# Reordering the q, k, v projection: turns between products, expert rows asked for earlier, high parts ahead of rotations

### What does this kernel compute?

```python
def _layernorm(x, axis=-1, eps=1e-05):
    m = jnp.mean(x, axis=axis, keepdims=True)
    v = jnp.var(x, axis=axis, keepdims=True)
    return (x - m) / jnp.sqrt(v + eps)
...
    q = (x @ Wq).reshape(b, n, N_HEADS, HEAD_DIM)
    k, v = jnp.split(ctx @ Wkv, 2, axis=-1)
...
    q = apply_axial_rope(q, pos_map)
    k = apply_axial_rope(k, ctx_pos_map)
...
x = x + _L0_xattn_ref(_layernorm(x), ctx_1024, ...)
x = x + _L0_ffn_ref(_layernorm(x), ...)          # top 2 of 8 experts
x = x + _L1_xattn_ref(_layernorm(x), ctx_1024, fside_BxSx2_0, fside_BxSx2_0, ...)
x = x + _L1_ffn_ref(x, ...)
```

### What does the change do?

The loads of expert rows of batch 0 go ahead of the weights and the context; those of later batches are asked for as ring places come free, two batches ahead. TensorE's turns are put between products, `combine` is cut by tiles and put between rotations, and ScalarE takes high parts of normed tokens ahead of high parts of rotations. The arithmetic stays.

```diff
@@ -1393,15 +1393,16 @@
                         sp.dma_start(to[:, at:at + SIDE, :], fp32(qk[:, n % RING, r, part, :])).then_inc(qk_out[n % RING], DMA)
 
             sp.dma_start(pos[:], pos_dram).then_inc(pos_in, DMA)
+            load_y(0)
+            load_y(1)
             sp.dma_start(wkv_raw, io["L1_xattn_Wkv"].rearrange("(k p) n -> p k n", p=P)).then_inc(wkv_in, DMA)
+            load_y(2)
+            load_y(3)
             load_context(0)
-            for i in range(TPB):
-                load_y(i)
             sp.dma_start(wq_raw, io["L1_xattn_Wq"].rearrange("(k p) n -> p k n", p=P)).then_inc(wq_in, DMA)
+            for t in range(TPB):
+                load_y(TPB + t)
             for b in range(B):
-                if b + 1 < B:
-                    for t in range(TPB):
-                        load_y((b + 1) * TPB + t)
                 if b:
                     store_pair(pair_of(b - 1, 3))
                 if b == B - 1:
@@ -1413,7 +1414,13 @@
                 store_pair(pair_of(b, 0))
                 if b + 1 < B:
                     load_context(b + 1)
+                if b + 2 < B:
+                    load_y((b + 2) * TPB)
+                    load_y((b + 2) * TPB + 1)
                 store_pair(pair_of(b, 1))
+                if b + 2 < B:
+                    load_y((b + 2) * TPB + 2)
+                    load_y((b + 2) * TPB + 3)
                 store_pair(pair_of(b, 2))
             store_pair(pair_of(B - 1, 3))
             for i in range(RING):
@@ -1474,20 +1481,28 @@
 
             tables(0)
             for b in range(B):
+                keys(b, 0)
                 if b:
-                    for t in range(TPB):
-                        normed(b, t)
-                keys(b, 0)
+                    normed(b, 2)
+                    normed(b, 3)
                 keys(b, 1)
-                for t in range(TPB):
-                    values(b, t)
                 if b == 0:
-                    for t in range(TPB):
-                        normed(b, t)
+                    normed(b, 0)
+                    normed(b, 1)
+                values(b, 0)
+                values(b, 1)
+                if b == 0:
+                    normed(b, 2)
+                    normed(b, 3)
+                values(b, 2)
+                values(b, 3)
                 queries(b, 0)
                 if b + 1 < B:
                     tables(b + 1)
                 queries(b, 1)
+                if b + 1 < B:
+                    normed(b + 1, 0)
+                    normed(b + 1, 1)
 
         @block.scalar
         def _(act):
@@ -1556,25 +1571,33 @@
                     nc.scalar.activation(wq[:, HI, k, q], raw_columns(wq_raw, k, 0)[:, q], ACT.Copy).then_inc(w_hi, 1)
             normalise(0)
             for b in range(B):
+                normed_hi(b, 0)
+                normed_hi(b, 1)
                 if b:
-                    for t in range(TPB):
-                        normed_hi(b, t)
+                    rotated_hi(pair_of(b - 1, 2))
+                else:
+                    copy_v(b, 0)
+                    copy_v(b, 1)
+                normed_hi(b, 2)
+                normed_hi(b, 3)
+                if b:
                     rotated_hi(pair_of(b - 1, 3))
-                copy_v(b, 0)
-                copy_v(b, 1)
+                    copy_v(b, 0)
+                    copy_v(b, 1)
+                else:
+                    copy_v(b, 2)
+                    copy_v(b, 3)
                 rotated_hi(pair_of(b, 0))
                 if b + 1 < B:
                     widen(b + 1)
-                copy_v(b, 2)
-                copy_v(b, 3)
-                if b == 0:
-                    for t in range(TPB):
-                        normed_hi(b, t)
+                if b:
+                    copy_v(b, 2)
+                    copy_v(b, 3)
                 rotated_hi(pair_of(b, 1))
                 if b + 1 < B:
                     copy_tables(b + 1)
                     normalise(b + 1)
-                rotated_hi(pair_of(b, 2))
+            rotated_hi(pair_of(B - 1, 2))
             rotated_hi(pair_of(B - 1, 3))
 
         @block.vector
@@ -1601,8 +1624,8 @@
             nc.vector.drain()
             nc.vector.tensor_scalar(mag[:], mag[:], -1.0, float(np.pi / 2), ALU.mult, ALU.add).then_inc(red_ready, 1)
 
-            def combine(b):
-                for t in range(TPB):
+            def combine(b, *tiles):
+                for t in tiles:
                     i = b * TPB + t
                     dve.wait_ge(y_landed[i % Y_RING], DMA * (i // Y_RING + 1))
                     nc.vector.scalar_tensor_tensor(out=x[:, i, :], in0=y_in[:, i % Y_RING, 0:D], scalar=experts.share[:, 0, i:i + 1],
@@ -1613,6 +1636,8 @@
                                                    op0=ALU.mult, op1=ALU.add)
                     nc.vector.drain().then_inc(combined, 1)
                     tile_stats(nc, stats, x, i)
+
+            def variance(b):
                 nc.vector.drain()
                 wait_count(dve, xn_ready, b * TPB)
                 for t in range(TPB):
@@ -1647,24 +1672,39 @@
                     last = nc.vector.tensor_tensor(tmp[:, first + 2 + r, :], source, (s, c)[r], ALU.mult)
                 last.then_inc(roped, 1)
 
-            combine(0)
+            combine(0, 0, 1, 2, 3)
+            variance(0)
             reciprocals(0)
-            for b in range(B):
-                if b == B - 1:
+            rope(pair_of(0, 0))
+            normed_lo(0, 0)
+            normed_lo(0, 1)
+            rope(pair_of(0, 1))
+            normed_lo(0, 2)
+            normed_lo(0, 3)
+            combine(1, 0, 1, 2, 3)
+            variance(1)
+            reciprocals(1)
+            rope(pair_of(0, 2))
+            for b in range(1, B):
+                more = b + 1 < B
+                if not more:
                     dve.wait_ge(combined, TILES)
                     for slot in range(early.SLOTS):
                         early.set_ones(nc.vector, early.kM[slot], early.ones_set)
-                if b:
-                    for t in range(TPB):
-                        normed_lo(b, t)
-                    rope(pair_of(b - 1, 3))
+                normed_lo(b, 0)
+                normed_lo(b, 1)
+                rope(pair_of(b - 1, 3))
+                if more:
+                    combine(b + 1, 0)
+                normed_lo(b, 2)
+                normed_lo(b, 3)
                 rope(pair_of(b, 0))
+                if more:
+                    combine(b + 1, 1)
                 rope(pair_of(b, 1))
-                if b == 0:
-                    for t in range(TPB):
-                        normed_lo(b, t)
-                if b + 1 < B:
-                    combine(b + 1)
+                if more:
+                    combine(b + 1, 2, 3)
+                    variance(b + 1)
                     reciprocals(b + 1)
                 rope(pair_of(b, 2))
             rope(pair_of(B - 1, 3))
```

### What did one profiled run look like?

The page is one execution under the profiler, slowest core; times in us unless marked ns, Lnnn a source line. Parts: engine busy times, 40 slices in busy tenths (PEclk is TensorE's granted clock), DMA queues, the critical chain, the costliest instruction groups (busy, mean ns, idle before and its releaser), DMA issues. The chain is left out here.

```text
span 1808.2 us, 25118 instructions
## 1 busy us (share of the span) xinstructions
PE 1627.4 (90%) x8534; PEld 1196.0 (66%) x8534; DVE 1066.2 (59%) x1957; ACT 786.5 (43%) x1239; POOL 455.5 (25%) x424
## 2 busy tenths in 40 slices
PE   6987599999848769999999998779999999999996
PEld 5766599999736543334343346557888888888884
DVE  5886622222257748888889936535555556544545
ACT  4653222333243415787877863433333332223321
POOL 1210122232254660111110001322323233333331
PEclk9999699999979877999999999979999999999997
DMA  8996126572155562222222111423333336422211
GB/s 281 343 355 200 42 96 231 189 261 77 62 209 187 174 189 65 65 72 72 72 72 72 55 19 47 182 91 96 126 126 103 106 127 274 146 86 66 81 51 58
DMA packets 109515, 236.12 MB, mean 131 GB/s; under 512 B 39808, under 2 KB 53248, under 8 KB 100688
## 3 DMA queue, kind: packets, MB, share of 16 engines
q1 hardware_dynamic: 103152, 214.06, 35.2%
q0 software_dynamic: 6240, 20.45, 3.4%
HBM read 274.71 MB, written 93.32 MB: 204 GB/s over the span
## 5 line engine op out<-in xcount | busy, mean ns | idle before, releaser
L1937 DVE TENSOR_REDUCE r_top<-r_ring 128x1 f32<-128x512 f32 x512 | 323.8, 680 | 36.0 <-PE r_ring L1834 31.7
L1920 ACT ACTIVATE r_probs<-r_st 128x1024 f32<-128x1024 f32 x256 | 248.1, 1021 | 49.7 <-PE r_st L1821 47.2
L2881 DVE TENSOR_TENSOR attn<-attn,f_u 128x512 f32<-128x512 f32 x132 | 90.8, 688 | 192.5 <-PE f_u L48 132.0
L48 PE MATMUL m_bank<-w_place,m_xT 128*128 x936 | 168.2, 329 | 3.9 <-DVE m_xT L1189 3.1
L48 PEld LDWEIGHTS m_bank<-w_place,m_xT 128*128 128x128 f32 x936 | 153.6, 191 | 8.0 <-issue 4.8
L2806 ACT ACTIVATE attn<-f_g 128x512 f32<-128x512 f32 x132 | 79.0, 598 | 180.2 <-PE f_g L56 124.3
L1855 PE MATMUL r_out<-r_probs,early_v 128*17 128x512 f32 x1024 | 136.4, 605 | 0.5 <-ACT r_probs L1920 0.3
L2834 POOL TENSOR_TENSOR wout_split<-attn,wout_split 128x512 fp32r<-128x512 f32 x66 | 85.7, 1298 | 200.4 <-ACT wout_split L2810 200.4
L48 PE MATMUL f_g<-late_xnT,late_weights 128*128 128x512 f32 x528 | 129.5, 395 | 7.2 <-PEq L2064 7.2
L2834 POOL TENSOR_TENSOR f_hidS<-attn,f_hidS 128x512 fp32r<-128x512 f32 x66 | 85.6, 1297 | 194.9 <-ACT f_hidS L2810 194.9
L48 PE MATMUL f_u<-late_xnT,late_weights 128*128 128x512 f32 x528 | 129.3, 394 | 0.0
(11 more groups left out here) (330 smaller groups left out, 3076.6 us busy)
## 6 DMA issues: line engine op xcount, KB each, us to landing
w_place<-expert_split SPq DMA_DIRECT2D x72, 1408.0 KB
w_place<-expert_split SPq DMA_DIRECT2D x36, 1024.0 KB
late_w_dram<-late_weights SPq DMA_DIRECT2D x11, 1920.0 KB
expert_split<-w_place SPq DMA_DIRECT2D x10, 1408.0 KB, 9.3
w_place<-expert_split SPq DMA_DIRECT2D x36, 384.0 KB
late_weights<-late_w_dram SPq DMA_DIRECT2D x11, 1024.0 KB
late_weights<-late_w_dram SPq DMA_DIRECT2D x11, 896.0 KB
early_slots<-y_rows SPq DMA_DIRECT2D x16, 512.0 KB
```

Of the source, the lines that this page charges most:

```text
L48: last = nc.tensor.matmul(out, l, r, start=(i == 0), stop=(i == len(passes) - 1))
L1920: nc.scalar.activation(probs[k][:, 2 * pair:2 * pair + 2, :], st_ps[pair][:], ACT.Exp, scale=SCALE).then_inc(exp_done, 1)
L1937: nc.vector.reduce_max(top[g % 2][:, q, h:h + 1], ring(place(q, h))[:], AXIS_X).then_inc(max_read, 1)
L2881: nc.vector.tensor_tensor(hid[:, c, var, :], hid[:, c, var, :], u_ps[c][:], ALU.mult).then_inc(hid_done, 1)
```

### How fast was the old version?

| | us |
|---|---|
| median of three runs | 1809.74 (1807.57 to 1813.83) |
| the profiled execution, its own time | 1809.97 |
| its span in the trace | 1808.2 |
| TensorE busy in the span | 1627.4 (90%) |
| VectorE busy | 1066.2 (59%) |
| ScalarE busy | 786.5 (43%) |
| GpSimd busy | 455.5 (25%) |

### Did it help?

The edit saved 1.1% of the run time.

The changed kernel takes 1788.95 us (median of four runs, 1786.15 to 1792.35) against 1808.65 us for the kernel before, run beside it: a ratio of 0.9885, 95% interval 0.9867 to 0.9902, so 19.7 us less. The forecast was 1790 us. In the trace the span falls by 20.1 us, from 1808.2 to 1788.1 us. The stage that was changed, counted from its first load to the first matmul of the attention, falls from 166.66 us (502.89 to 669.55) to 145.81 us (502.38 to 648.19), by 20.85 us; the rest of the span grew by 0.7 us, so the whole gain lies in this stage.

A forecast was written before the change was run, and what follows sets the result against it. TensorE was taken to set the stage's pace, stopping at batch boundaries. Stops 21.8 us, slow products 4.4 and batch 0's 5 made some 30 us at best; less some 10 lost, 1790 us was predicted, range 1780 to 1801.

The forecast's parts named there:

- The stops, 21.8 us counted: Before batches 1, 2 and 3 TensorE waits for normed tokens: 15.9 us for VectorE's low parts, 5.9 us for ScalarE's normalisation.
- 4.4 us for products that run slowly after them: Key products after a stop run slowly, 7.20 us against 5.74 for values: 1.5 us at each of three boundaries.
- Batch 0, taken as 5 us: Early expert rows and turns between values bring query products earlier; normalisation moves some 3 us at most; gain taken as 5 us.
- What is given back, some 10 us: VectorE's third rotation, behind the whole combination, frees the next keys' bank: 2 to 3 us lost per batch, tail included in total.
- Spread between rotations it meets GpSimd more often: VectorE's combination, 1.88 + 1.63 us a tile at its slowest, meets GpSimd more often when spread between rotations.
- The way to slower: Every combination at 3.5 us a tile, rotations and stores queueing; three batches each lose about 3 us net: 1818 us; chance slower 0.04.

### Why was the prediction right?

**The main cause.** TensorE set the pace of the stage and stood at every batch boundary, because VectorE's low parts of the normed tokens (what is left of a value when its high part is split off) came late; the change lets ScalarE's high parts, which the low parts wait for, go first, spreads VectorE's combination, and brings the start of batch 0 forward. TensorE's waits for low parts fell from 15.9 to 2.4 us, VectorE's for high parts from 17.1 to 3.2, the stage from 166.66 to 145.81 us, and the kernel by 19.7 us to 1788.95 us, where 1790 had been forecast. The first of these causes was shown both ways: with ScalarE's order alone the stage of the kernel before fell by 5.6 us, and with that order taken back the stage of the changed kernel grew by 5.3. No single part carries the gain. Taken back one at a time from the changed kernel, ScalarE's order costs 5.3 us of the stage, the spread combination 4.6 (some 3 of it through one pass that took 8.12 us in the only trace), the early expert rows 3.5, the order inside batch 0 2.3 and the turns between key products 1.4 (0.9 of it ahead of the place where the kernels differ): 17.1 of 20.85 us, each good to about 1 us. What the rest comes from was not shown: the parts may help one another, and no run took back the asking for expert rows of later batches two batches ahead. In the kernel before VectorE waited for such rows once only, 3.5 us in batch 0, so in later batches that earlier asking had no wait of its own to remove.

**The stops, 21.8 us counted, plus 4.4 us for products that run slowly after them.** Right in size. One of the four waits for low parts, 1.12 us, belongs to batch 0 and not to a boundary, so the stops at boundaries were 20.7 us; the slow key products were 1.8, 1.5 and 2.0 us, 5.3 in all. Together 26.0 us were to be had, against 26.2 counted.

**Batch 0, taken as 5 us.** Too small: TensorE ended its queries 7.2 us sooner after the first load (6.2 to 7.2 in seven kernels with the same batch 0). The reason given for 5 was right, since ScalarE's split of the query weights and its table load, 1.28 us from 521.62 on, still stand ahead of the normalisation; its square root came 23.5 to 23.6 us after the first load in three kernels with the old load order and 20.5 to 21.6 in ten with the new one, so 2 to 3 us sooner. Left out was the rest: with turns between the value products the stops there became short, and products no longer ran slowly. With the old load order in the changed kernel the stop was 5.09 us and the two value products behind it took 4.69 us instead of 3.03.

**What is given back, some 10 us.** The prediction put it at 2 to 3 us per batch, since VectorE's third rotation stands behind the whole combination and frees the bank that the next key product needs. In sum 13.3 us of stops and slow products are left at the boundaries. That is 3.3 us more than taken, and the 2.2 us too few taken for batch 0 made up for most of it: that 1790 was met to 1 us is in part luck. (With the measured sizes the sum is 26.0 + 7.2 - 13.3 = 19.9 us, against 20.85 measured for the stage; the last 1 us is not assigned. The prediction's own terms sum to 31.2 - 10 = 21.2 us, 1788.5 us, before its rounding.) The place of the loss was half wrong.
- At the first boundary 2.66 us of stop and 2.0 us of slow product are left, for the reason given. The trace books the stop to ScalarE's normalisation, which stands behind the combination as the third rotation does; that rotation's last operation, in the row below, ended at 548.68 us, and the key product started at 548.83. With the second expert row left out in batches 1 to 3 the stop and the slow product were gone, and the stage was 10.8 us shorter.
- The second boundary lost 1.0 us instead of 2 to 3: waits of the two key products for the third and the fourth rotation, 0.31 and 0.73 us.
- The third lost 7.6 us, and most of it to something that the prediction did not name: in the last batch VectorE writes ones for the attention, four times 0.91 us, ahead of the low parts. Those rows stood in the trace of before at the same place, hidden in a wait that was put down to low parts. With the ones written behind the second key rotation, TensorE ended 5.65 us sooner.
- "Spread between rotations it meets GpSimd more often" was wrong as a cost. In batches 2 and 3, the only ones whose combination is spread, its eight passes took 10.2 us before and 10.3 after. Where they did meet GpSimd more is batch 1, whose combination stays in one piece: 7.9 us before, when GpSimd stood idle beside three of the four tiles, and 9.5 after.

The third rotation's last operation at the first boundary (start, us, engine, line):

```profile
548.00 0.68 DVE L1672 TENSOR_TENSOR q_tmp<-q_qk,wout_raw 128x512 f32<-128x512 f32 x1
```

**The way to slower** (every tile's combination at 3.5 us, rotations and stores queueing behind it, 1818 us) did not happen. After the change the two passes take 38.2 us over 16 tiles, 2.4 us a tile. In batch 2, where VectorE is busy for 24.69 of 27.01 us, TensorE waited for its rotations for 1.0 us only.

**What is still open.** How much of the 13.3 us is contention between VectorE and GpSimd, and how much is simply VectorE's work, was not separated. An estimate for the first boundary: at the 0.74 us that a pass takes undisturbed, the eight passes of batch 1 would take 5.9 us instead of 9.5, and the 3.6 us between them are more than the stop of 2.66; no run took the contention away by itself.

**A faster version.** With the ones written later and the attention's early loads in two halves around a store, the kernel takes 1782.44 us, 1.45% under the kernel before. The ones alone gave 1.5 us of the stage, since their 16 loads then stood ahead of the last stores on the issuing queue; with the halves it was 3.7 us.

### What carries over to other kernels?

When several engines pass tiles round a loop, look at the stop of the busiest engine and follow it back to the order in another engine's list: here one line moved on ScalarE was worth 5.3 us of the stage taken back and 5.6 alone. Add to each stop the products that run slowly behind it, but ask of every boundary by itself what stands in the lists ahead of the instruction waited for, since the one odd batch (first or last) keeps the loss. When an engine ends sooner, check that the queue which stores its results can start sooner too. And before a difference between two traces is believed, look at a part that is the same in both, here good to 1 us, and at the longest single instruction, here one pass of 8.12 us.

### What did the runs show of the hardware?

**TensorE's clock after short stops.** At the first boundary of the changed kernel TensorE was busy for 1.34 of 4 us, and the granted clock fell to 0.50, 1.2 GHz, for the 4 us that followed, though TensorE was busy in all of them (columns: stretch, its length, busy time and number of instructions of TensorE, its weight loads, VectorE, ScalarE and GpSimd, granted clock, DMA share, GB/s):

```profile
544.00:548.00 4.00, 1.34 (x7) 0.91 (x6) 3.38 (x12) 1.92 (x4) 0.00 (x0) 0.81 0.99 373
548.00:552.00 4.00, 4.00 (x14) 3.25 (x13) 2.95 (x6) 3.33 (x6) 3.24 (x3) 0.50 1.03 397
552.00:556.00 4.00, 4.00 (x21) 3.32 (x20) 3.93 (x5) 1.52 (x3) 4.00 (x4) 0.84 0.44 139
```

This is what makes a stop cost more than its length: 2.66 us of stop, and 5.06 us instead of 3.03 for the key product behind it. The Trainium skill, "TensorE: Matmul & The Clock Gate", section "Part 1: The HAM clock gate", has the same two levels and says that the slow one is the default, which activity lifts; these rows agree.

**VectorE beside GpSimd.** In the changed kernel one pass of the combination, both tensor inputs in SBUF, takes 0.74 us while GpSimd rests and up to 1.64 us while it works, and GpSimd's operations stretch too. Durations, in order of time (start, us, engine, line):

```profile
509.04 0.74 DVE L1631 SCALAR_TENSOR_TENSOR x_tokens<-early_slots,expert_share,x_tokens 128x512 f32<-128x512 f32 x1
...
550.00 1.27 POOL L1362 TENSOR_TENSOR q_tmp<-q_tmp 128x512 f32<-128x512 f32 x1
...
554.39 1.62 DVE L1634 SCALAR_TENSOR_TENSOR x_tokens<-early_slots,expert_share,x_tokens 128x512 f32<-128x512 f32 x1
555.43 1.74 POOL L1362 TENSOR_TENSOR q_tmp<-q_tmp 128x512 f32<-128x512 f32 x1
556.13 0.69 DVE L77 BATCH_NORM_STATS2 token_stats<-x_tokens 128x6 f32<-128x512 f32 x1
...
558.53 0.69 DVE L1672 TENSOR_TENSOR q_tmp<-q_qk,wout_raw 128x512 f32<-128x512 f32 x1
```

The moments, with one input, and the rotation, with one input in PSUM, take 0.69 us while GpSimd works; of the three only the passes with two inputs in SBUF stretch. GpSimd's operation took 1.27 us beside such neighbours and 1.74 us beside a pass. The Trainium skill, "SBUF — State Buffer", section "Who interferes with whom", says just this: a VectorE instruction with two SBUF inputs contends with a GpSimd instruction that reads SBUF, and one with at most one SBUF input, outside the modes that use both of its ports, does not. The rows agree. The sharing is not always even: with the combination in one piece one pass took 8.12 us and ended 0.6 us after GpSimd's last operation, while GpSimd's operations beside it stayed at 1.30 to 1.32 us.
